# Another order of the tanhs, silus, results and products in a loop of 30 steps

**Trace summary.** How to read it: one execution, slowest core, us unless ns; L and a number is a source line. 1 busy time by engine, 2 the same in 40 slices (tenths; PEclk the granted TensorE clock), 3 DMA queues, 4 the chain that set the end, 5 groups by cost and what they waited for, 6 DMA issues and landing times.

```text
span 162.3 us, 3920 instructions; the slowest of 8 cores (161.7 to 162.3 us)
## 1 busy us (share of the span) xinstructions
PE 147.6 (91%) x1108; PEld 131.3 (81%) x1108; DVE 147.2 (91%) x493; ACT 142.5 (88%) x502; POOL 61.5 (38%) x220
## 2 busy tenths in 40 slices
PE   7889899999999899999999999999999999999992
PEld 7667899887788788888888888888888888988882
DVE  0898989999999999999999999899999999999993
ACT  3496329999999999999999999999999999999991
POOL 4007206444533444433433344433333344443332
PEclk9999999999999999999999999999999999999999
DMA  4720000000000000000000000000000000000003
GB/s 112 210 82 4 2 0 0 8 0 0 0 2 4 2 0 0 4 0 0 2 2 4 0 0 0 6 4 0 0 0 4 0 2 2 4 0 0 0 0 129
DMA packets 1604, 2.39 MB, mean 15 GB/s; under 512 B 176, under 2 KB 816, under 8 KB 1584
## 3 DMA queue, kind: packets, MB, share of 16 engines
q1 hardware_dynamic: 1152, 1.64, 3.3%
q10 hardware_dynamic: 432, 0.52, 1.1%
HBM read 1.64 MB, written 0.52 MB: 13 GB/s over the span
## 4 chain that ended last, share of the span: by engine, by line
PE 41%; DVE 26%; ACT 19%; issue 7%; DMA 2%; POOL 2%; DVEq 0%; POOLq 0%; ACTq 0%
PE ps L773 20%; PE ps L766 14%; PE ps L760 7%; ACT T L414 7%; DVE H L656 6%; ACT T L420 6%; ACT G L429 6%; DVE st L467 5%; DVE ps L656 3%; DVE U L639 3%; DMA x_in<-in_x 2%; DVE root L483 2%; DVE H L602 1%; DVE part L544 1%; DVE mask L557 1%
## 5 line engine op out<-in xcount | busy, mean ns | idle before, releaser
L773 PE MATMUL ps<-w_eff,g_t 128*128 128x128 f32 x480 | 62.8, 284 | 0.0
L773 PEld LDWEIGHTS ps<-w_eff,g_t 128*128 128x128 f32 x480 | 57.4, 191 | 1.8
L760 PE MATMUL ps<-T,ident 128*128 128x128 f32 x232 | 44.8, 303 | 8.8 <-ACT T L420 8.8
L760 PEld LDWEIGHTS ps<-T,ident 128*128 128x128 f32 x232 | 32.4, 189 | 18.6 <-ACT T L420 14.5
L467 DVE BATCH_NORM_STATS2 st<-G 128x6 f32<-128x256 f32 x120 | 44.3, 422 | 0.0
L656 DVE SCALAR_TENSOR_TENSOR ps<-ps,root,b_row 128x128 f32<-128x128 f32 x116 | 40.4, 348 | 3.0
L337 POOL TENSOR_SCALAR factors<-st 128x16 f32<-128x16 f32 x60 | 12.8, 213 | 68.7 <-DVE st L467 64.5
L433 ACT COPY g_t<-ps 128x256 f32<-128x256 f32 x120 | 35.8, 395 | 0.0
L766 PE MATMUL ps<-ident,G 128*128 128x128 f32 x240 | 32.3, 278 | 0.0
L327 POOL TENSOR_TENSOR H<-V,b_row 128x128 f32<-128x128 f32 x58 | 26.1, 455 | 12.2 <-ACT V L441 11.6
L766 PEld LDWEIGHTS ps<-ident,G 128*128 128x128 f32 x240 | 26.6, 141 | 1.8
(11 more groups left out here) (56 smaller groups left out, 70.9 us busy)
## 6 DMA issues: line engine op xcount, KB each, us to landing
out<-o_sb SPq DMA_DIRECT2D x2, 256.0 KB, 2.1
adj_in<-in_adj ACTq DMA_DIRECT2D x2, 128.0 KB, 4.7
x_in<-in_x SPq DMA_DIRECT2D x2, 128.0 KB, 4.2
x_in<-in_x SPq DMA_DIRECT2D x1, 256.0 KB, 6.5
adj_in<-in_adj ACTq DMA_DIRECT2D x1, 256.0 KB, 6.8
gw_sb<-in_L_gnn_weight SPq DMA_DIRECT2D x1, 256.0 KB, 7.0
rows<-in_vectors SPq DMA_DIRECT2D x1, 256.0 KB, 6.7
fw_sb<-in_L_ffn_W SPq DMA_DIRECT2D x1, 64.0 KB, 6.9
```

Source lines behind the costliest of these rows:

```text
L760: nc.tensor.matmul(u_ps[g], ident[:], T[:, j, e], start=False, stop=True, skip_group_check=True).then_inc(sum_ready[g], 1)
L773: nc.tensor.matmul(result_ps[g], g_t[:, j, e], w_eff[:], start=False, stop=True, skip_group_check=True).then_inc(product_ready[g], 1)
```

**Old kernel.**

| what | value |
|---|---|
| median time of 3 runs | 164.78 us (164.24 to 166.12) |
| the profiled execution's own time | 164.32 us |
| its span | 162.3 us (cores: 161.7 to 162.3) |
| TensorE matmul busy | 147.6 us, 91% |
| VectorE busy | 147.2 us, 91% |
| ScalarE busy | 142.5 us, 88% |
| GpSimd busy | 61.5 us, 38% |
| granted TensorE clock in the 40 slices | 9 tenths or more in each |
| chain that ended last | PE 41%, DVE 26%, ACT 19%, issue 7% |

**Task.**

```python
def step(h, _):
    h = h + 0.01 * jnp.tanh(h)
    h = h * jax.nn.sigmoid(h)
    h = _layernorm(h, ln_w, ln_b)
    h = jnp.einsum('bsc,dc->bsd', h, W) + b
    return (h, None)
x, _ = jax.lax.scan(step, x, None, length=N_ITERS)   # N_ITERS = 30

x = x + _L0_gnn_ref(_layernorm(x, axis=-1), ...)
x = x + _L0_ffn_ref(_layernorm(x, axis=-1), ...)     # the 30 steps
```

**Patch.** It changes orders alone. On ScalarE, the single tanhs of graphs 0, 1 and 6 and that of duo 1 for the next step are put behind and between the two scaled results of this step; that of duo 2 and graph 7 open the step, and the four silus follow in a row. On VectorE the results go 0, 1, 2, 6, 4, 7 in place of 1, 0, 2, 7, 4, 6, with the second wave's root still behind the first of them; the last of a duo, which signals the store, changes with it. On TensorE the added tanhs go 1, 0, 6, 7 in place of 0, 1, 7, 6, and the products 0, 3, 1, 5, 2, 6, 4, 7 in place of 1, 3, 0, 5, 2, 7, 4, 6.

```diff
--- before.py
+++ after.py
@@ -440,20 +440,25 @@
                 act.wait_ge(root_op[w], root_ops(w, FIRST_STEP + i))
                 nc.scalar.activation(V[:, j, e], result_ps[g], ACT.Copy, scale=root_of(g)).then_inc(scaled[g], 1)
 
+            tanh_of_graph(0, 0)
+            tanh_of_graph(0, 1)
+            tanh(0, 1)
+            tanh_of_graph(0, 6)
             for i in range(STEPS):
-                tanh_of_graph(i, 0)
-                tanh_of_graph(i, 1)
-                tanh(i, 1)
+                tanh(i, 2)
                 tanh_of_graph(i, 7)
-                tanh(i, 2)
-                silu(i, 0)
-                tanh_of_graph(i, 6)
-                for j in range(1, DUOS):
+                for j in range(DUOS):
                     silu(i, j)
                 for j in range(DUOS):
                     copy_gt(i, j)
-                for g in BY_ACT:
-                    scaled_result(i, g)
+                scaled_result(i, 3)
+                if i + 1 < STEPS:
+                    tanh_of_graph(i + 1, 0)
+                scaled_result(i, 5)
+                if i + 1 < STEPS:
+                    tanh_of_graph(i + 1, 1)
+                    tanh(i + 1, 1)
+                    tanh_of_graph(i + 1, 6)
 
 
         @block.vector
@@ -660,7 +665,7 @@
                 elif g in LAST_OF_DUO:
                     done.then_inc(o_ready[j], 1)
 
-            LAST_OF_DUO = (0, 2, 4, 6)
+            LAST_OF_DUO = (1, 2, 4, 7)
 
             for i in range(STEPS):
                 n = FIRST_STEP + i
@@ -669,9 +674,9 @@
                 for j in range(DUOS):
                     g_stats(i, j)
                 root_step(n, 0, ROOT_OPS - 1)
-                result(i, 1)
+                result(i, 0)
                 root_step(n, 1, ROOT_OPS - 1)
-                for g in (0, 2, 7, 4, 6):
+                for g in (1, 2, 6, 4, 7):
                     result(i, g)
 
 
@@ -773,15 +778,15 @@
                 nc.tensor.matmul(result_ps[g], g_t[:, j, e], w_eff[:], start=False, stop=True,
                                  skip_group_check=True).then_inc(product_ready[g], 1)
 
-            for g in (0, 1, 7, 6):
+            for g in (0, 1, 6, 7):
                 first_h_plus_tanh(g)
             for i in range(STEPS):
                 if i > 0:
-                    for g in (0, 1, 7, 6):
+                    for g in (1, 0, 6, 7):
                         plus_tanh(i, g)
                 for j in range(DUOS):
                     turn(i, j)
-                for g in (1, 3, 0, 5, 2, 7, 4, 6):
+                for g in (0, 3, 1, 5, 2, 6, 4, 7):
                     product(i, g)
```

**After the run.** Faster: a run takes 1.5% less time than it did.

The change made the kernel faster: 162.65 us (162.11 to 163.05) against 165.1 us for the kernel before beside it, a ratio of 0.985 with a 95% interval of 0.981 to 0.989, or 1.8 to 3.2 us.

A forecast was written before the change was run, and what follows sets the result against it. The 30-step loop bounds the kernel, one closed chain of 2.28 us to duo 1's tanh plus 2.23 us to the next first copy, 4.51 us. Both halves stay, costing nothing to 0.6 us: 165.0 us, range 162.8 to 167.2.

The forecast's parts named there:

- The step of the prediction that failed: ScalarE from duo 1's tanh to the next first copy: same eight instructions reordered, 2.23 us again, at most 0.02 more.
- The cause: TensorE gets its last tanh, now graph 7's, about 0.25 us earlier than graph 6's at 101.18; counted as gained elsewhere.
- The first half: First copy to duo 1's tanh, which waits for graph 2's result on VectorE: 2.28 us, left as it is.
- The statistics: On VectorE, freed by silu 0, which moves 0.17 us later: they start about 0.12 us later, feeding GpSimd and second root.
- the slack ahead of graph 2's result: The second root, fed by VectorE's statistics, has about as much slack there as the statistics' delay of about 0.12 us.
- The way to the other side: ScalarE's wait for the second root, not graph 2, held duo 1's tanh: 0.1 us a step, 161.8 us; over 1% faster: 0.22.

**Why the prediction was wrong.**

The forecast was 165.0 us, 162.8 to 167.2, that is no gain; measured were 162.65 us against 165.1. The main cause of the gain is that a wait of about 0.08 us in each step, in front of the last silu on ScalarE (that of the last duo of graphs, silu 3) is gone. Graphs 6 and 7 need TensorE to add the tanh to h before their silu, and the tanh of graph 6 stood behind silu 0. TensorE's sum then ended 0.04 us ahead of the last silu, which started 0.69 us behind the second; with the tanh ahead of silu 0 it is 0.61 us, and the step fell from 4.51 to 4.43 us. The loop of steps took 131.7 us before and 129.8 us after, the whole kernel 2.45 us less.

- **The step of the prediction that failed:** that from duo 1's tanh to the next first copy (ScalarE's first copy out of PSUM in a step) "ScalarE runs without a gap", so that another order of the same eight instructions had to take 2.23 us again. It took 2.14 us. I took the lack of idle time for the lack of a wait. Two silus in a row on ScalarE overlap by 0.11 us when nothing holds the second; here the overlap was 0.03 us, and the missing 0.08 us was the wait. With graph 7's tanh put behind two silus the same wait was longer than the overlap, was printed as 0.33 us idle behind TensorE, and the kernel took 176.6 us in its one run, with 4.88 us a step.
- **The cause was named and put aside:** that the last tanh would reach TensorE 0.25 us earlier was right (from the first copy, 3.38 us before and 3.13 us after in the trace), but I gave it no effect on the time. It was on the path, and 0.08 us of the 0.25 were enough to end the wait.
- **The first half was right:** graph 2's result held duo 1's tanh, 2.28 us behind the first copy in both kernels. (It is VectorE's third result in both, not the fourth as the forecast had it; nothing hangs on that.)
- **The statistics were right in sign and about in size, from a wrong reading:** forecast 0.12 us later behind silu 0's 0.17, measured 0.09 us (3.60 to 3.69 us behind the first copy). The forecast had silu 0 free them in the kernel before; there VectorE's own sums came last, about 0.09 us behind what silu 0 would have allowed, and took up half of its delay. That they cost nothing, as said, had another reason than the slack ahead of graph 2's result: on ScalarE, by the second scaled result and the tanhs behind it, the old order had only 0.02 us left, and the tanhs put between the scaled results made room there. With graph 6's tanh moved alone, the second scaled result waited 0.19 us for the root, the two tanhs behind it started late, duo 1's tanh came at 2.41 us, and the kernel took 164.8 us against 165.2 us, no difference that the times could tell; the loop of steps took 130.9 us in the trace, in the mean of the cores 0.7 us less than before instead of 1.9.
- **The way to the other side had the right sign and the wrong mechanism:** it said that the wait for the second root alone held the step, at 161.8 us. With the tanhs put between the scaled results and nothing else changed, the kernel took 164.7 us against 165.2 us, again no difference that the times could tell, and the loop took 131.7 us as before.

So neither move alone changed the time beyond its interval, with ratios of 0.997 and 0.998. In the traces the first shortens the loop by 0.7 us and the second by nothing, and both together on ScalarE, with VectorE's and TensorE's orders as before, bring all of the gain: 162.66 us with a ratio of 0.987, and a loop of 129.7 us. Two loops of nearly the same length stood side by side. One goes from the last added tanh by TensorE's sum to the last silu, the other from silu 0 by the statistics and the second root to ScalarE's second scaled result and the tanhs behind it. Cutting the first lengthens the second, and the second move makes room for that.

Two things stay open. The times fell by 2.45 us and the loop of steps in the profiled executions by 1.9 us; the difference lies within the interval of 1.8 to 3.2 us, and no run asked whether it is more than that. And no run had the orders of VectorE and TensorE alone; beside the two moves on ScalarE they change the loop by at most 0.1 us.

**What to carry to other kernels.**

Where an engine's instructions overlap, look at the distance between starts and compare it with the same pair elsewhere: 0.69 us against 0.61 us was a wait though the engine showed no idle time. A dense stretch can be called fixed only when the inputs of each instruction in it are seen to have come early. And when two loops tie, try the moves together as well as alone: one alone shortened the loop by 0.7 us, too little for the times to tell, the other by nothing, and the pair by 2.0 us, with a time 1.3% shorter.

**What the runs showed of the hardware.**

VectorE's add of two SBUF tiles is held up by an add of GpSimd. In the first four steps GpSimd does one more add of 0.73 us. One of them, from the timeline of the kernel after, GpSimd and VectorE:

```profile
37.12 0.73 POOL L320 TENSOR_TENSOR x1b<-x,b_raw 128x256 f32<-128x256 f32 x1
...
37.38 1.08 DVE L644 TENSOR_TENSOR U<-H,T 128x256 f32<-128x256 f32 x2
```

The two adds of VectorE took 1.08 us together in place of 0.75 us. In the kernel after, the first of such a pair took 0.74 to 0.76 us by itself on all cores instead of 0.42 us, and it started while GpSimd's add ran. GpSimd's took 0.72 to 0.73 us in each case, so no run shows that it is held up in turn. The first five steps gained next to nothing from the change. In the step shown, VectorE's late sum of duo 1 holds silu 1, which starts 0.43 us behind silu 0 in place of 0.27 us. The Trainium skill, page "SBUF — State Buffer", section "SBUF: two separate sides", says that a VectorE instruction with two inputs in SBUF and a GpSimd instruction that reads SBUF take turns at a shared pair of ports, the later one blocked for the whole of the earlier. The trace agrees as far as it goes: VectorE's first add ends 0.28 us behind GpSimd's, in each of the four steps, on all cores and in both kernels, although in the first step of the kernel before it had started 0.1 us later and took only 0.62 to 0.64 us.
